# A transformer block on eight cores: whole-group scores, unsplit down products, an earlier turn of the fifth block, and a normalisation shared by two engines

### What is the reference?

```python
xn = layernorm(x)                                  # x: 32 x 256 x 128, float32
q  = xn @ wq.T + bq                                # keys and values are q too
qh = q.reshape(16, b, s, 8)                        # a plain reshape: a block is 16 tokens, 256 rows of 8
a  = softmax(qh @ qh.T / sqrt(128)) @ qh           # per block
attn = a.reshape(b, s, 128) @ wu.T + bu
h  = silu((xn @ w1.T) * s1) * ((xn @ w2.T) * s2)   # 128 -> 512, ternary weights
h  = gelu((h @ h1.T) * t1)                         # 512 -> 512
h  = gelu((h @ h2.T) * t2)
out = x + attn + (h @ w3.T) * s3                   # 512 -> 128
```

### Which lines change?

Scores are always made by whole groups; from the third group on (`EARLY = 4`) they use three slots, and the last two hidden units move to banks 0 and 1. The third group's scores stand behind the last hidden unit instead of ahead of the last two. Each tile's down products run in one piece, both in bank 7. The fifth sub-block (s = 4) is turned among the dense units into a spare part of `probs`, ahead of the third and fourth, so that three turns stay in the attention loop instead of four. The flag's last steps move to a later place. For tile 1, VectorE normalises sub-blocks 0 and 1, and ScalarE centres sub-blocks 2 and 3 with a negated mean and scales them when the reciprocal deviation is there.

```diff
-HIDDEN_BANKS = 4, 5, 0, 1, 2, 3, 4, 5, 7, 6, 4, 5, 7, 6, 4, 5
-EARLY = 10
+HIDDEN_BANKS = 4, 5, 0, 1, 2, 3, 4, 5, 7, 6, 4, 5, 7, 6, 0, 1
+EARLY = 4
+TURNS = 0, 1, 4, 2, 3, 5, 6, 7
...
+    spare = probs[:, E_RING - 1, 0].rearrange("p g (u t) -> p (g u) t", u=1)
+    turned = rows[:, 0], rows[:, 1], rows[:, 0], rows[:, 1], spare, rows[:, 0], rows[:, 1], rows[:, 0]
...
-        first = 2 * (i % 2) if i < EARLY else 2 * ((i - EARLY + 2) % SCORE_SLOTS)
+        first = 2 * (i % 2) if i < EARLY else 2 * (i % SCORE_SLOTS)
...
-    def down_bank(u):
-        return bank[:, 4 + u]
+    def down_bank():
+        return bank[:, 7]
...
+            move_turned(4)
             move_turned(2)
             move_turned(3)
-            for s in range(RING, SUBS):
-                move_turned(s)
+            move_turned(5)
+            move_turned(6)
+            move_turned(7)
...
+            def negate_means(u):
+                dve.wait_ge(sem["rstd_ready"], u)
+                nc.vector.tensor_scalar(minus_mean, mem["moments"][:, u, :, 0], -1.0, None, ALU.mult).then_inc(sem["negated"], 1)
...
-            def normalise(u):
+            def normalise_half(u):
                 dve.wait_ge(sem["rstd_ready"], u + 1)
-                for s in range(SUB):
+                for s in range(SUB // 2):
...
+            negate_means(1)
             xn_low(0)
-            normalise(1)
+            normalise_half(1)
...
                     worst_low_bits()
+                    turn(4)
                     turn(2)
                     turn(3)
...
             add_feed_forward(0)
-            raise_flag()
             turn_outputs(0)
             add_feed_forward(1)
             features_out(0)
-            turn(4)
+            turn(5)
             add_attention(0)
             for s in range(1, SUBS - 2):
                 turn_outputs(s)
+                if s == 3:
+                    read_worst()
                 features_out(s)
-                if s + RING < SUBS:
-                    turn(s + RING)
+                if s == 1:
+                    turn(6)
+                if s == 3:
+                    turn(7)
+                    raise_flag()
                 add_attention(s)
...
+            def centre_other_half(u):
+                act.wait_ge(sem["negated"], 1)
+                for s in range(SUB // 2, SUB):
+                    nc.scalar.activation(xn_nat[:, u, s], x_nat[:, u, s], ACT.Identity, bias=minus_mean[:, s:s + 1]).then_inc(sem["centred_act"], 1)
+
+
+            def scale_last_half(u):
+                act.wait_ge(sem["rstd_ready"], u + 1)
+                for s in range(SUB // 2, SUB):
+                    act.wait_ge(sem["centred_act"], s - SUB // 2 + 1)
                     nc.scalar.activation(xn_nat[:, u, s], xn_nat[:, u, s], ACT.Copy, scale=mem["rstd"][:, u, s:s + 1]).then_inc(sem["normed_act"], 1)
...
+                if n == E_RING - 1:
+                    act.wait_ge(sem["moved0"], 32)
...
             xn_high(0)
+            centre_other_half(1)
+            scale_last_half(1)
...
-                for s in range(SUB):
+                for s in (0, 1, 2, 3) if u == 0 else (0, 2, 1, 3):
...
-            pe.wait_ge(sem["exp_done"], 4)
-            scores(2, (0, 1))
             hidden(14)
             hidden(15)
-            down(0, (0, 1, 2, 3))
-            flip_worst()
+            pe.wait_ge(sem["exp_done"], 4)
+            pe.wait_ge(sem["gelu_done"], 12)
+            scores(2, (0, 1))
+            down(0)
             weighted_values(0)
             pe.wait_ge(sem["exp_done"], 5)
-            scores(3, (0,))
+            pe.wait_ge(sem["gelu_done"], 16)
+            scores(3, (0, 1))
             weighted_values(1)
-            pe.wait_ge(sem["exp_done"], 6)
-            scores(3, (1,))
-            down(1, (0, 1))
             pe.wait_ge(sem["exp_done"], 7)
-            scores(4, (0,))
-            down(1, (2, 3))
-            pe.wait_ge(sem["exp_done"], 8)
-            scores(4, (1,))
+            scores(4, (0, 1))
+            down(1)
             flip_outputs(0)
-            pe.wait_ge(sem["ff_added"], TILES)
             pe.wait_ge(sem["exp_done"], 9)
             scores(5, (0, 1))
```

More of the change, by code:

```diff
@@ L92, in fast @@
     q_square = mem["probs"][:, 1].rearrange("p h g n -> p (h g) n")
-    q_parts, turned = mem["q_parts"], mem["rows"][:].rearrange("p n u s e -> p n u (s e)")
+    q_parts, rows = mem["q_parts"], mem["rows"][:].rearrange("p n u s e -> p n u (s e)")
     o_tok, o_inv, o_nat, o_feat = mem["hf"][:, 0:2], mem["o_inv"], mem["o_nat"], mem["o_feat"]
@@ L98, in fast @@
     hidden_out = (mid_hi, mid_lo), (up_hi, up_lo)
-    zeros = mid_lo[:, 0, 0]
+    zeros, minus_mean = mid_lo[:, 0, 0], mem["var_eps"][:, 0]
+    spare = probs[:, E_RING - 1, 0].rearrange("p g (u t) -> p (g u) t", u=1)
+    turned = rows[:, 0], rows[:, 1], rows[:, 0], rows[:, 1], spare, rows[:, 0], rows[:, 1], rows[:, 0]
+    worst_row = bank[0:1, 7, 3 * P:4 * P]
     moved_slots = xn_hi[:], xn_lo[:], mid_hi[:, :, 0], mid_hi[:, :, 1]
@@ L169, in move_turned @@
             def move_turned(s):
-                sp.wait_ge(sem["turned"], 2 * (s + 1))
+                sp.wait_ge(sem["turned"], 2 * (TURNS.index(s) + 1))
                 if s < 2:
@@ L176, in move_turned @@
                     sp.wait_ge(sem["scores_done"], 2 * HALVES * (s - RING + 1))
-                sp.dma_start(moved_slots[s % RING].bitcast(F32), turned[:, s % 2]).then_inc(sem[f"moved{s % RING}"], 16)
+                sp.dma_start(moved_slots[s % RING].bitcast(F32), turned[s]).then_inc(sem[f"moved{s % RING}"], 16)
             def store(first, end):
@@ L387, in shift, with read_worst @@
                 nc.vector.tensor_scalar(mem["shift"][:], spread_column, -SCORE_SCALE, None, ALU.mult).then_inc(sem["shift_ready"], 1)
+            def read_worst():
+                dve.wait_ge(sem["worst_flipped"], 1)
+                dve.wait_ge(sem["o_flipped"], 4)
+                nc.vector.tensor_reduce(out=mem["peak"][:, 1:2], in_=worst_row, axis=AX.X, op=ALU.max).then_inc(sem["flag_steps"], 1)
             def raise_flag():
                 parts = mem["flag_parts"]
-                dve.wait_ge(sem["worst_flipped"], 1)
                 dve.wait_ge(sem["peak_done"], 1)
-                nc.vector.tensor_reduce(out=mem["peak"][:, 1:2], in_=flip_area(1)[0:1], axis=AX.X, op=ALU.max).then_inc(sem["flag_steps"], 1)
                 nc.vector.tensor_scalar(parts[:, 0:1], mem["peak"][:, 0:1], LARGEST_EXPONENT / SCORE_SCALE, None, ALU.is_le).then_inc(sem["flag_steps"], 1)
@@ L407, in turn @@
                     dve.wait_ge(sem["transposed"], TILES)
-                else:
-                    dve.wait_ge(sem[f"moved{(s - 2) % RING}"], 16 * ((s - 2) // RING + 1))
-                nc.vector.transpose(turned[:, s % 2, 0].rearrange("p (h c t r) -> p r c h t", h=HALVES, c=CHUNKS, t=BLOCK_TOK),
+                elif s == 4:
+                    dve.wait_ge(sem["gated"], UNITS)
+                else:
+                    reused = {2: 0, 3: 1, 5: 2, 6: 3, 7: 5}[s]
+                    dve.wait_ge(sem[f"moved{reused % RING}"], 16 * (reused // RING + 1))
+                nc.vector.transpose(turned[s][:, 0].rearrange("p (h c t r) -> p r c h t", h=HALVES, c=CHUNKS, t=BLOCK_TOK),
                                     src.rearrange("p (r c) a d -> p r c (a d)", c=CHUNKS).unsqueeze(3).broadcast_to([P, NJ // CHUNKS, CHUNKS, 2, 2 * HD])
                                     ).then_inc(sem["turned"], 1)
-                nc.vector.transpose(turned[:, s % 2, 1].rearrange("p (h j t) -> p j h t", h=HALVES, j=NJ),
+                nc.vector.transpose(turned[s][:, 1].rearrange("p (h j t) -> p j h t", h=HALVES, j=NJ),
                                     src.unsqueeze(3).broadcast_to([P, NJ, 2, 2, HD])).then_inc(sem["turned"], 1)
@@ L448, in add_feed_forward @@
                 to = y_sum[:, u * TT:(u + 1) * TT]
-                nc.vector.scalar_tensor_tensor(out=to, in0=down_bank(u), scalar=scales[:, 4 * KB:4 * KB + 1], in1=to, op0=ALU.mult, op1=ALU.add
+                nc.vector.scalar_tensor_tensor(out=to, in0=down_bank(), scalar=scales[:, 4 * KB:4 * KB + 1], in1=to, op0=ALU.mult, op1=ALU.add
                                                ).then_inc(sem["ff_added"], 1)
@@ L529, in scale_other_half @@
                     act.wait_ge(sem["centred"], s + 1)
+                    nc.scalar.activation(xn_nat[:, u, s], xn_nat[:, u, s], ACT.Copy, scale=mem["rstd"][:, u, s:s + 1]).then_inc(sem["normed_act"], 1)
+            def centre_other_half(u):
[6 more added lines that the diff above has]
+                    act.wait_ge(sem["centred_act"], s - SUB // 2 + 1)
                     nc.scalar.activation(xn_nat[:, u, s], xn_nat[:, u, s], ACT.Copy, scale=mem["rstd"][:, u, s:s + 1]).then_inc(sem["normed_act"], 1)
@@ L645, in flip_inputs @@
                     else:
-                        pe.wait_ge(sem["normed"], 2 + s + 1)
+                        pe.wait_ge(sem[("normed", "normed_act")[s // 2]], 2 + s % 2 + 1)
```

(38 more changed lines are left out.)

### What did one profiled run look like?

How to read it: one execution, slowest core, us unless ns; L and a number is a source line. 1 busy time by engine, 2 the same in 40 slices (tenths; PEclk the granted TensorE clock), 3 DMA queues, 4 the chain that set the end, 5 groups by cost and what they waited for, 6 DMA issues and landing times.

```text
span 94.1 us, 1702 instructions; the slowest of 8 cores (92.2 to 94.1 us)
## 1 busy us (share of the span) xinstructions
PE 84.2 (90%) x630; PEld 56.1 (60%) x630; DVE 67.3 (72%) x135; ACT 68.6 (73%) x91; POOL 26.6 (28%) x39
## 2 busy tenths in 40 slices
PE   3999999989999999999999989999999949999420
PEld 3776477658888886786768835544445425544210
DVE  2278866899588699779978995295879792445730
ACT  6004379999985975598998599787999988996000
POOL 6044579980029993020019810000000000000000
PEclk9999999999999999999999999999999999999997
DMA  2989999300006209486400083005041508002020
GB/s 52 204 184 285 251 341 336 134 0 0 7 0 167 60 26 236 52 254 62 43 7 0 0 328 118 0 7 207 16 183 40 221 27 316 0 0 66 7 61 12
DMA packets 13357, 10.14 MB, mean 108 GB/s; under 512 B 8736, under 2 KB 10912, under 8 KB 13088
## 3 DMA queue, kind: packets, MB, share of 16 engines
q1 hardware_dynamic: 13344, 9.97, 37.0%
HBM read 4.73 MB, written 1.05 MB: 61 GB/s over the span
## 4 chain that ended last, share of the span: by engine, by line
PE 51%; DVE 16%; ACT 13%; DMA 9%; issue 4%; POOL 2%; ACTq 0%; DVEq 0%; POOLq 0%
PE bank L706 31%; ACT probs L588 7%; PE bank L772 7%; DMA mid_hi<-rows 5%; PE bank L750 4%; DMA rows<-in_x 3%; ACT probs L546 3%; DVE rows L410 2%; PE bank L718 2%; POOL rstd L220 2%; DVE up_lo L343 2%; PE bank L658 2%; DVE stats L292 2%; DVE hf L336 2%; DVE hf L419 1%
## 5 line engine op out<-in xcount | busy, mean ns | idle before, releaser
L588 ACT ACTIVATE probs<-bank,shift 128x1024 f32<-128x1024 f32 x32 | 33.0, 1125 | 2.8 <-PE bank L750 2.8
L772 PE MATMUL bank<-probs,v_all 128*32 128x256 f32 x256 | 16.9, 385 | 0.2 <-ACT probs L588 0.2
L706 PE MATMUL bank<-up_hi,w_hi 128*128 128x512 f32 x32 | 13.0, 406 | 0.3 <-DVE up_lo L343 0.3
L706 PE MATMUL bank<-mid_hi,w_hi 128*128 128x512 f32 x32 | 13.1, 408 | 0.0
L706 PE MATMUL bank<-mid_lo,w_hi 128*128 128x512 f32 x32 | 12.5, 392 | 0.0
L706 PE MATMUL bank<-up_lo,w_hi 128*128 128x512 f32 x32 | 12.5, 391 | 0.0
L772 PEld LDWEIGHTS bank<-probs,v_all 128*32 128x32 f32 x256 | 7.0, 109 | 5.6 <-ACT probs L588 0.7
L410 DVE STREAM_TRANSPOSE rows<-q_parts 128x512 f32<-128x512 f32 x8 | 9.2, 1147 | 0.0
L232 POOL CAST up_hi<-hf 128x512 fp32r<-128x512 f32 x7 | 5.5, 809 | 12.9 <-ACT hf L570 12.9
L638 PE MATMUL bank<-mid_lo 128*128 128x512 f32 x18 | 7.4, 586 | 1.5 <-DVE mid_lo L285 1.5
L570 ACT ACTIVATE bank<-bank,small 128x512 f32<-128x512 f32 x9 | 5.9, 659 | 2.9 <-PE bank L706 2.9
(11 more groups left out here) (78 smaller groups left out, 138.9 us busy)
## 6 DMA issues: line engine op xcount, KB each, us to landing
raw<-in_weights SPq DMA_DIRECT2D x2, 1024.0 KB, 10.2
mid_hi<-rows SPq DMA_DIRECT2D x4, 512.0 KB, 3.5
xn_hi<-rows SPq DMA_DIRECT2D x2, 512.0 KB, 3.1
xn_lo<-rows SPq DMA_DIRECT2D x2, 512.0 KB, 3.4
rows<-in_x SPq DMA_DIRECT2D x2, 256.0 KB, 3.4
raw<-in_weights SPq DMA_DIRECT2D x2, 256.0 KB, 8.8
y_sum<-in_xT SPq DMA_DIRECT2D x1, 512.0 KB, 9.5
kept_queries<-q_full SPq DMA_DIRECT2D x2, 256.0 KB, 3.1
```

Of the source, the lines that this page charges most:

```text
L588: nc.scalar.activation(probs[:, n % E_RING, half].rearrange("p g m -> p (g m)"), score_slot(2 * n + half).rearrange("p g n -> p (g n)"), A ...
L706: last = nc.tensor.matmul(hidden_bank(n), w_hi[:, at + i * HID:at + i * HID + P], h[:, u, i], start=(i == 0 and part == 0), stop=(i == KB ...
L772: last = nc.tensor.matmul(out, v_all[:, s, HALVES * g + h, c * HD:c * HD + QUAD], probs[:, n % E_RING, g // 2, g % 2, c * POS:(c + 1) * PO ...
```

### How long did it take before?

| | before |
|---|---|
| median of 3 executions | 95.45 us (95.4 to 96.47) |
| profiled execution, device time | 95.92 us |
| its span, slowest core (0) | 94.1 us (cores 92.2 to 94.1) |
| granted clock of the cores, mean | 0.981 to 0.995 |
| TensorE matmul busy | 84.2 us, 90% |
| ScalarE busy | 68.6 us, 73% |
| VectorE busy | 67.3 us, 72% |
| GpSimd busy | 26.6 us, 28% |

### Faster or slower?

The kernel now needs 2.5% less time.

The changed kernel takes 93.27 us (median of 4 executions, 93.16 to 93.40) against 95.50 us before on the same chip: 2.23 us less, a ratio of 0.9748 with a 95% interval of 0.9699 to 0.9797. The forecast was 92.75 us between 91.6 and 94.4.

The account below looks back on a forecast made before the run. The prediction took ScalarE's 28 exponents to bound the stretch after the dense layers. Its terms, 0.70 + 1.51 + 0.44 + 0.45 = 3.1 us, about 2.7 to stay, gave 95.45 - 2.7 = 92.75 us, between 91.6 and 94.4.

Parts of the forecast that it names:

- the early gaps: ScalarE's first three gaps among half-group scores and split down products; whole groups and placed down products close most of 1.51 us.
- the third group's scores: Moved from ahead of the last two hidden units to behind them, hidden by last GELU and table load: 0.44 us.
- the late gap: ScalarE's gap at 78.03 us behind a turned block's transfer; turning the fifth block early should remove it: 0.70 us.
- the normalisation: Splitting it shortens the three flips behind VectorE and the dense chain; less a later first SiLU, counted as 0.45 us.
- the 0.4 us held back: Part of the summed gain not counted on: of 3.1 us, about 2.7 were expected to stay.
- The strongest way to the other side: TensorE's queue overruns one exponent by 0.35 us in each of 14 groups: 4.9 us back, 97.2 us; slower given 0.06.

### Why the prediction came close, and where it was wrong

The main cause of the 2.23 us is the new use of the PSUM banks: a third score slot from the third group on, and the last two hidden units in banks 0 and 1, so that the third group's scores can stand behind them (the flag's later steps came along). Made alone, with the three other parts of the change taken back, it took 94.12 us, by the ratio (0.9822) 1.70 us less than before. Two things make that up. The run of hidden units is 0.74 us shorter, and that it takes the banks is shown: the third group's scores moved behind them without new banks gained nothing (95.87 us). The last 20 exponents run without the gap, 0.80 us, because the transfer of the seventh block took 3.2 to 3.4 us instead of 4.9 to 5.1; why it did is not shown. The fourth and fifth group's whole scores and unsplit down products are worth about 0.40 us (93.70 us with TensorE's old order put back), the shared normalisation about 0.28 us (93.50 us without it); the intervals of both overlap the changed kernel's. The three sum to 2.38, against 2.41 by the ratio of 0.9748, a closer match than intervals of 0.2 to 0.5 us to either side can vouch for. The early turn alone is worth nothing that could be measured: 93.17 us with the fifth block turned late again.

The prediction's direction and time held: 92.75 us forecast, 93.27 measured, inside its range of 91.6 to 94.4. Of its four terms, 3.1 us with 2.7 to stay, one failed in size, two in the cause that it gave, and one came out a little small. Measured, the four come to 0.40 us for the early gaps (1.51 forecast), 0.74 for the third group's scores (0.44), 0.80 for the late gap (0.70) and 0.28 for the normalisation (0.45), 2.2 us together. So the nearness is in part luck: the 1.1 us that the early gaps did not give were mostly made up by the 0.4 us held back and by terms that gave more than was counted, for reasons that the prediction did not have.

- **Whole groups and unsplit down products should close most of 1.51 us of ScalarE's early gaps.** This is the step that failed. The gaps of the trace after add up to 1.37 us, one of them 1.20, and the old order put back costs 0.40 us. The prediction read that stretch as bound by ScalarE and took its gaps for something that an order could close. But behind the first exponents TensorE is the limit there, up to the seventh group's scores. In the kernel before, the chain of work that ended last runs over TensorE from 56.31 us on, save one sum of VectorE's (core 0; scores are L750, weighted values L772, down products L718):

```profile
56.31 0.51 PE bank L750 x4
56.82 1.00 PE bank L772 x16
57.82 0.43 PE bank L750 x4
58.25 1.12 PE bank L718 x4
59.37 0.43 PE bank L750 x4
59.80 1.13 PE bank L718 x4
60.93 0.02 issue
60.95 0.76 DVE y_sum L449
```

Against the changed kernel with TensorE's old order put back, TensorE's work shrinks by 1.05 us, 0.84 of it because a half group that stands alone takes it 0.43 us, as long as a whole one; 0.74 us of that came back as two waits of TensorE, 0.35 us for an exponent and 0.39 us for VectorE's sum of the down products, which the next weighted values wait for.

- **The 0.44 us of the third group's scores leave the path because they move behind the last hidden units.** The term was sized too small and its cause was incomplete. Moving them alone, in the kernel before, changed nothing (95.87 us, ratio 1.0011): the 15th hidden unit then waited 0.45 us for its bank, which a GELU was still to read. With the last two hidden units in free banks, the stretch from the first hidden product to the last GELU is 0.74 us shorter: the 0.44 us of the scores, and 0.29 us because two runs of 16 hidden products with scores between them took 3.89 and 3.88 us before and 32 in a row 7.48 after. That the 0.29 us are the price of switching between products of 32 and of 128 rows is our reading; no run isolates it. The chain of the kernel before shows both runs and the scores between them (L750):

```profile
44.83 3.89 PE bank L706 x16
48.72 0.44 PE bank L750 x8
49.16 3.88 PE bank L706 x16
```

- **The 0.70 us gap goes because three turns instead of four stand in the attention loop.** The gap went, and the saving is there (20.21 us from the seventh group's exponents to the last one, against 21.01), but the early turn was not needed for it. The gap also goes with the new banks alone, and it does not come back with the late turn. The gap was a transfer of 5.1 us instead of 3.2, and that one met a packet of TensorE's instructions. With the instructions shifted by 114 in the kernel before, the long transfer and the gap moved from the seventh block to the sixth, and the time stayed at 95.86 us. In the changed kernel the long transfer is the sixth block's (4.6 to 5.4 us), and the early turn has it start at about 62 us, some 8.5 us ahead of its scores, so nothing waits. That the early turn guards against such a meeting is argued from this slack; no run shows a time gained by it. What spared the transfer with the new banks alone stays open: it was issued as late, 4.1 us ahead of its scores, and the packet fell into it on all eight cores, 2.8 to 3.0 us behind its issue, yet it took 3.2 to 3.4 us.
- **The shared normalisation shortens the three flips and the dense chain, 0.45 us.** The mechanism fits and the size was somewhat high: the flips of the normalised tokens that TensorE makes behind VectorE fall from 0.84 to 0.44 us in the chain, the hidden products start for good 0.38 us earlier, and about 0.28 us of the time hang on it.

The strongest way to the other side, that whole groups would overrun the length of one exponent in each of 14 groups, did not come: the last 20 exponents run in 20.21 us, without a gap.

### What carries over to other kernels?

Before moving work off the path of a busy engine, ask what the work behind it waits for: here the moved scores had filled a wait for a PSUM bank, and only freeing the bank made the move pay. Where two engines are both nearly full in a stretch (TensorE 96% and ScalarE 88% of 53 to 65 us before), the gaps of the one came from the work of the other, so a gain is to be sized by the sum of the work on the engine that is waited for, together with the new waits that the new order gives it. In the kernel before, transfers were issued some 4 us ahead of their use, and the one that took 5 us stalled ScalarE, in the seventh block or, with the instructions shifted, in the sixth. Issued 8.5 us ahead, a transfer of 4.6 to 5.4 us stalled nothing. Slack is a safer aim than an order in which a transfer happens to be short.

### What did the runs show of the hardware?

- One packet of instructions, 0.02 MB on a DMA queue of its own, can make a transfer of 512 KB behind the dense layers last as long as 5.4 us, where those that met no packet took 2.9 to 3.8 us. The long transfer moved with the packet when instructions were added. Not every packet did that: one that began 2.8 to 3.2 us behind the issue left some transfers at 3.2 to 3.7 us and went with 4.9 to 5.2 us in others. In the kernel before, it came 3.1 us behind the issue of the seventh block's transfer on core 0, and the transfer took 5.1 us; with the new banks alone it came 2.9 us behind it, and the transfer took 3.3 us. What decides is not in the traces.
- Half a group of 32-row products costs TensorE 0.43 us when it stands between other products, as much as a whole group, 0.44 us; two halves one behind the other cost no more than the whole.
